# A new order of the opening events, values' groups eight turns later, turned maxima ahead of the values' projection

## The edit

START is rewritten: the first keys' projection `kk` comes ahead of the third chunk's statistics, the waves' weights `wf` ahead of the second chunk's transposition, the third and fourth chunks' transpositions ahead of more of the maxima, and of the four values' groups in it two stay, at its end. `FIRST_VALUES_AT` places the other groups of the first set in turns 0 to 5. A later set `g` has its first group at turn `16 g - 7` instead of `16 g - 15`. In the plan `mq` is entered ahead of `v`, so that in a turn that holds both TensorE turns the maxima first. The filling multiplications ahead of `rk` fall away. The tables' semaphore is split into one for cosines and one for sines, and waits that the old order had made needless are put in place.

```diff
--- before.py
+++ after.py
@@ -77,15 +77,17 @@
 
 
 START = [
-    ("lv", 0), ("wh", 0), ("wl", 0), ("ln", 0), ("xt", 0), ("lv", 1), ("xl", 0), ("ln", 1), ("f3", 0), ("lv", 2), ("rk", 0, 0), ("kk", 0, 0),
-    ("xt", 1), ("ln", 2), ("wf",), ("qp", 0), ("xl", 1), ("fe",), ("qs", 0), ("lv", 3), ("kf", 0, 0), ("qh", 0), ("ql", 0), ("f3", 1),
-    ("rk", 0, 1), ("kk", 0, 1), ("kn", 0, 0), *mx_events(0, 0, 0), ("f3", 2), ("f3", 3), ("xt", 2), ("ln", 3), ("kf", 0, 1), ("xl", 2), *mx_events(0, 0, 1),
-    ("rk", 0, 2), ("kk", 0, 2), ("kn", 0, 1), ("gx",), *mx_events(0, 1, 0), ("xt", 3), ("vw",), ("vl",), ("kf", 0, 2), ("xl", 3), *mx_events(0, 1, 1),
-    ("rk", 0, 3), ("kk", 0, 3), ("kn", 0, 2), *mx_events(0, 2, 0), ("kf", 0, 3), *mx_events(0, 2, 1), ("wh", 1), ("wl", 1), ("v", 0, 0), ("kn", 0, 3),
-    *mx_events(0, 3, 0), ("v", 0, 1), *mx_events(0, 3, 1), ("v", 0, 2), ("v", 0, 3), ("kk", 1, 0), ("me", 0), ("mq", 0), ("qp", 1),
+    ("lv", 0), ("wh", 0), ("wl", 0), ("ln", 0), ("xt", 0), ("lv", 1), ("f3", 0), ("xl", 0), ("ln", 1), ("kk", 0, 0), ("lv", 2),
+    ("rk", 0, 0), ("wf",), ("xt", 1), ("qp", 0), ("xl", 1), ("fe",), ("ln", 2), ("lv", 3), ("kf", 0, 0), ("qs", 0), ("kk", 0, 1),
+    ("rk", 0, 1), ("qh", 0), ("f3", 1), ("xt", 2), *mx_events(0, 0, 0), ("xl", 2), ("kn", 0, 0), ("ln", 3), *mx_events(0, 0, 1),
+    ("rk", 0, 2), ("kk", 0, 2), ("f3", 2), ("kf", 0, 1), ("vw",), ("xt", 3), *mx_events(0, 1, 0), ("kf", 0, 2), ("xl", 3), ("kn", 0, 1),
+    ("wh", 1), *mx_events(0, 2, 0), ("ql", 0), ("rk", 0, 3), ("kk", 0, 3), ("vl",), ("f3", 3), *mx_events(0, 1, 1), ("wl", 1),
+    ("kf", 0, 3), *mx_events(0, 2, 1), ("kn", 0, 2), *mx_events(0, 3, 0), ("gx",), ("kn", 0, 3), *mx_events(0, 3, 1), ("me", 0),
+    ("kk", 1, 0), ("v", 0, 1), ("qp", 1), ("mq", 0), ("v", 0, 0),
 ]
 
-WARM = {("xt", 0): 32, ("rk", 0, 0): 4}
+
+WARM = {("xt", 0): 32}
 
 
 
@@ -98,7 +100,9 @@
 MAX_AT = ((-8, 0, 0), (-7, 0, 1), (-6, 1, 0), (-5, 1, 1), (-4, 2, 0), (-3, 2, 1), (-2, 3, 0), (-1, 3, 1))
 FIRST_MAX_AT = ((-7, 0, 0), (-6, 0, 1), (-5, 1, 0), (-5, 1, 1), (-4, 2, 0), (-3, 2, 1), (-2, 3, 0), (-1, 3, 1))
 MAX_TURNED_AT = -1
-FIRST_VALUES_AT = (0, 0, 0, 0, 0, 1, 3, 5)
+FIRST_VALUES_AT = (0, 0, 0, 1, 1, 3, 3, 5)
+
+VALUES_AT = 1 - TURNS
 DEN_AT, PROJ_AT = TURNS + 2, TURNS + 3
 EXPERT_AT = {("gh",): 44, ("gl",): 44, ("lt",): 56, ("rank", 0): 56, ("rank", 1): 56,
              ("hd",): 57, ("rank", 2): 57, ("rank", 3): 57, ("ct",): 59, ("ex", 0, 0): 59, ("ex", 0, 1): 61, ("ex", 1, 0): 61, ("ex", 1, 1): 61}
@@ -152,11 +156,10 @@
             at(full, b + (KEYS_AT, FIRST_KEYS_AT)[p == 1][c], "kk", p, c)
     for p in range(1, PAIRS):
         at(cols, TURNS * p + MAX_TURNED_AT, "me", p)
+        at(full, TURNS * p + MAX_TURNED_AT, "mq", p)
     for g in range(PAIRS // GROUP):
         for s in range(BLOCKS // V_BLOCKS[g]):
-            at(full, GROUP * TURNS * (g - 1) + 1 + s * V_BLOCKS[g] // 2 * 2 if g else FIRST_VALUES_AT[s], "v", g, s)
-    for p in range(1, PAIRS):
-        at(full, TURNS * p + MAX_TURNED_AT, "mq", p)
+            at(full, GROUP * TURNS * g + VALUES_AT + s * V_BLOCKS[g] // 2 * 2 if g else FIRST_VALUES_AT[s], "v", g, s)
     for ev, t in EXPERT_AT.items():
         at(full, t, *ev)
 
@@ -258,7 +261,7 @@
         k_banks = [bank(f"k_bank{i}") for i in range(2)]
         ring = [bank(f"ring{i}") for i in range(RING_SLOTS)]
 
-        x_here, tables_here, four_here = ([sem(f"{n}{c}") for c in range(CHUNKS)] for n in ("x_here", "tables_here", "four_here"))
+        x_here, cos_here, sin_here, four_here = ([sem(f"{n}{c}") for c in range(CHUNKS)] for n in ("x_here", "cos_here", "sin_here", "four_here"))
         w_here, wv_here, wf_here, swapped_here = sem("w_here"), sem("wv_here"), sem("wf_here"), sem("swapped_here")
         ident_here, gate_here, route_here = sem("ident_here"), sem("gate_here"), sem("route_here")
         down_here, acc_here, wo_here, out_there = sem("down_here"), sem("acc_here"), sem("wo_here"), sem("out_there")
@@ -339,8 +342,8 @@
                 return slice(CHUNK * c, CHUNK * (c + 1))
 
             def load_tables(c):
-                load(cos[:, cols(c)], cos_in[:, cols(c)], tables_here[c])
-                load(sin[:, cols(c)], sin_in[:, cols(c)], tables_here[c])
+                load(cos[:, cols(c)], cos_in[:, cols(c)], cos_here[c])
+                load(sin[:, cols(c)], sin_in[:, cols(c)], sin_here[c])
 
             def load_x(c):
                 load(x[:, PER * c:PER * (c + 1), :], x_in[:, PER * c:PER * (c + 1), :], x_here[c])
@@ -499,8 +502,7 @@
                                      xh[:, 0:OWN], xl[:, 0:OWN])
                 elif kind == "rk":
                     _, p, c = ev
-                    if c == 0:
-                        pe.wait_ge(wl_done, 1)
+                    pe.wait_ge(wl_done, 1)
                     wait_read(pe, ("xt", c))
                     w, at = slice(P * RK, P * (RK + 1)), slice(CHUNK * c, CHUNK * (c + 1))
                     last = three(to[:, :], wh[p % 2][:, w], wl[p % 2][:, w], xh[:, at], xl[:, at])
@@ -512,9 +514,8 @@
                         last = three(to[:, OWN * j:OWN * (j + 1)], wh[s][:, w], wl[s][:, w], xh[:, 0:OWN], xl[:, 0:OWN])
                 elif kind == "v":
                     _, g, s = ev
-                    if g == 0 and s == 0:
+                    if g == 0:
                         pe.wait_ge(wvl_done, 1)
-                    if g == 0 and s % 2 == 0:
                         wait_read(pe, ("xt", s // 2))
                     wide = GROUP * P + (EXPERTS if g == LAST_GROUP else 0)
                     w = slice(GROUP * P * g, GROUP * P * g + wide)
@@ -596,8 +597,10 @@
                     _, p, c = ev
                     n = CHUNKS * p + c
                     w, at = slice(P * K, P * (K + 1)), slice(CHUNK * c, CHUNK * (c + 1))
-                    if p and c == 0:
+                    if c == 0:
                         pe.wait_ge(wl_done, p + 1)
+                    if p == 0:
+                        wait_read(pe, ("xt", c))
                     if n >= 2:
                         wait_low(pe, n - 2)
                     three(k_banks[n % 2][:, :], wh[p % 2][:, w], wl[p % 2][:, w], xh[:, at], xl[:, at]).then_inc(k_filled, 1)
@@ -842,7 +845,7 @@
                 elif kind == "rk":
                     _, p, c = ev
                     at = slice(CHUNK * c, CHUNK * (c + 1))
-                    dve.wait_ge(tables_here[c], 32)
+                    dve.wait_ge(sin_here[c], 16)
                     if c >= 2:
                         dve.wait_ge(k_waved, c - 1)
                     dve.tensor_tensor(k_turns[c % 2][:, :], to[:, :], sin[:, at], ALU.mult).then_inc(emptied["dve"], 1)
@@ -851,6 +854,8 @@
                     n = CHUNKS * p + c
                     at, k = slice(CHUNK * c, CHUNK * (c + 1)), k_banks[n % 2][:, :]
                     dve.wait_ge(k_filled, n + 1)
+                    if p == 0:
+                        dve.wait_ge(cos_here[c], 16)
                     if p:
                         if n == CHUNKS:
                             dve.wait_ge(swapped_here, 16)
@@ -875,6 +880,9 @@
                     p = ev[1]
                     if p:
                         dve.wait_ge(q_low_done, p)
+                    else:
+                        dve.wait_ge(cos_here[0], 16)
+                        dve.wait_ge(sin_here[0], 16)
                     dve.tensor_tensor(q_turn[:, :], to[:, OWN:2 * OWN], sin[:, 0:OWN], ALU.mult)
                     dve.tensor_tensor(q_sum[:, :], to[:, 0:OWN], cos[:, 0:OWN], ALU.mult).then_inc(emptied["dve"], 1)
                 elif kind == "mx":
```

## The computation

```python
xn = _layernorm(x)                              # x: (1, 2048, 128)
q, k, v = split(xn @ w_qkv.T)                   # 16 heads of 64
fenc = fourier @ w_fproj.T + b_fproj
q = q * cos + rotate_half(q) * sin + fenc
k = k * cos + rotate_half(k) * sin + fenc
attn = softmax(einsum('bhid,bhjd->bhij', q, k) * 64 ** -0.5)
a = einsum('bhij,bhjd->bhid', attn, v) @ w_out.T + b_out
# experts: the two best of softmax(xn @ w_router.T), with a capacity,
# weights made to sum to 1, silu(xn @ w_gate.T) @ w_down[e].T
return x + a + experts
```

## Where the time went without the edit

| what | value |
|---|---|
| time, median of 3 runs (lowest to highest) | 302.12 us (298.34 to 324.21) |
| time of the profiled execution | 299.58 us |
| its span, slowest core (all cores) | 297.7 us (288.5 to 297.7) |
| TensorE busy (PE) | 270.4 us, 91% |
| VectorE busy (DVE) | 202.8 us, 68% |
| GpSimd busy (POOL) | 164.1 us, 55% |
| ScalarE busy (ACT) | 132.7 us, 45% |
| chain of waits, by engine | PE 73%, DVE 11%, ACT 5%, issue 5%, DMA 4% |

### Profiler output for the unedited kernel

How to read it: one execution, slowest core, us unless ns; L and a number is a source line. 1 busy time by engine, 2 the same in 40 slices (tenths; PEclk the granted TensorE clock), 3 DMA queues, 4 the chain that set the end, 5 groups by cost and what they waited for, 6 DMA issues and landing times.

```text
span 297.7 us, 6284 instructions; the slowest of 8 cores (288.5 to 297.7 us)
## 1 busy us (share of the span) xinstructions
PE 270.4 (91%) x2414; PEld 201.5 (68%) x2414; DVE 202.8 (68%) x418; ACT 132.7 (45%) x237; POOL 164.1 (55%) x103
## 2 busy tenths in 40 slices
PE   8757889789999999999999999989999998798995
PEld 8534557667767777777777777767777665565554
DVE  3645675576858895887687677767776786249482
ACT  2454644435644464355535553455355533341211
POOL 0123311466756885688568847784788567600610
PEclk9968999799999999999999999999999999788899
DMA  5996002511243121112111311131112111000000
GB/s 114 252 267 214 2 1 62 143 26 37 62 100 127 35 67 35 37 37 70 29 35 39 86 24 32 30 85 23 29 37 54 26 36 32 0 2 0 0 2 18
DMA packets 10428, 17.19 MB, mean 58 GB/s; under 512 B 2486, under 2 KB 4120, under 8 KB 10144
## 3 DMA queue, kind: packets, MB, share of 16 engines
q1 hardware_dynamic: 10400, 16.81, 22.3%
HBM read 9.33 MB, written 0.13 MB: 32 GB/s over the span
## 4 chain that ended last, share of the span: by engine, by line
PE 73%; DVE 11%; ACT 5%; issue 5%; DMA 4%; SPq 2%; DVEq 0%; ACTq 0%
PE ring L404 22%; PE oT L404 20%; PE scores_at L404 20%; PE k_bank L404 11%; DMA probs<-in_x 3%; DVE mparts L884 3%; DVE acc L928 2%; DVE k_bank L867 1%; ACT kh L690 1%; ACT probs L668 1%; SPq L336 1%; DVE cos L787 1%; DVE kl L873 1%; DMA k_turn<-k_sin 1%; SPq L383 1%
## 5 line engine op out<-in xcount | busy, mean ns | idle before, releaser
L323 POOL TENSOR_TENSOR sums<-sums,probs 128x1024 f32<-128x1024 f32 x45 | 107.1, 2381 | 57.9 <-ACT probs L630 42.5
L884 DVE TENSOR_REDUCE mparts<-ring 128x1 f32<-128x512 f32 x128 | 82.5, 686 | 48.1 <-PE ring L404 47.2
L630 ACT ACTIVATE probs<-scores_at 128x1024 f32<-128x1024 f32 x64 | 65.9, 1030 | 91.6 <-PE scores_at L404 81.7
L404 PE MATMUL oT<-probs,v 128*64 128x256 f32 x512 | 64.2, 393 | 0.0
L404 PEld LDWEIGHTS oT<-probs,v 128*64 128x64 f32 x512 | 34.5, 139 | 21.8 <-issue 7.8
L404 PE MATMUL scores_at<-qh,kh 64*128 64x256 f32 x256 | 42.7, 326 | 5.1 <-issue 4.2
L404 PEld LDWEIGHTS scores_at<-qh,kh 64*128 64x128 f32 x256 | 25.0, 187 | 19.4 <-issue 16.6
L404 PE MATMUL scores_at<-ql,kh 64*128 64x256 f32 x256 | 37.1, 281 | 0.0
L404 PE MATMUL scores_at<-qh,kl 64*128 64x256 f32 x256 | 37.0, 280 | 0.0
L404 PE MATMUL scores_at<-mq,share 64*128 64x256 f32 x256 | 36.9, 279 | 0.0
L690 ACT CAST kh<-k_bank 128x512 fp32r<-128x512 f32 x32 | 18.8, 586 | 32.9 <-DVE k_bank L867 31.0
(11 more groups left out here) (130 smaller groups left out, 423.9 us busy)
## 6 DMA issues: line engine op xcount, KB each, us to landing
k_turn<-k_sin SPq DMA_DIRECT2D x112, 64.0 KB, 2.1
w_raw<-in_w SPq DMA_DIRECT2D x6, 192.0 KB, 2.6
probs<-in_x SPq DMA_DIRECT2D x4, 256.0 KB, 7.6
cos<-in_cos SPq DMA_DIRECT2D x4, 256.0 KB, 7.4
sin<-in_sin SPq DMA_DIRECT2D x4, 256.0 KB, 9.6
swapped<-in_swapped SPq DMA_DIRECT2D x1, 1024.0 KB, 12.7
wd<-in_wd SPq DMA_DIRECT2D x1, 1024.0 KB, 5.9
probs<-in_four SPq DMA_DIRECT2D x4, 196.0 KB
```

Of the source, the lines that this page charges most:

```text
L323: eng.tensor_tensor(to, to if n > 1 else old, new, ALU.add).then_inc(summed, 1)
L404: return pe.matmul(o, l, r, start=start, stop=stop, skip_group_check=True)
L630: act.activation(probs[:, t % SLOTS, :, :, :].rearrange("p a b c -> p (a b c)"), scores_at[:, :, :].rearrange("p a b -> p (a b)"), ACT.Exp ...
L884: dve.tensor_reduce(mparts[:, OWN_BLOCKS * h + i_q, c:c + 1], to[:, :], AX.X, ALU.max).then_inc(emptied["dve"], 1)
```

## Timing with the edit

Change in run time: -3.7%.

The change made the kernel faster: 289.81 us (median of 4 runs, 287.80 to 290.62) against 301.57 us (median of 4 runs), a ratio of 0.963, 95% interval 0.953 to 0.974. Some executions run in a slower state, in which cores of one die show a lower granted clock (in one further down two cores show 0.87, and it took 310.22 us); the medians keep them and the ratios leave them out. The profiled execution took 289.32 us. Its span is 287.5 us on core 4, the slowest (282.1 to 287.5 us); the mean of the eight spans fell from 293.8 to 284.2 us, by 9.6 us.

A forecast was written before the change was run, and what follows sets the result against it. TensorE was taken to bound the kernel from the first scores on, sharing a chain with loads, VectorE and ScalarE before. Terms of 3.5, 1.5 and 1.5 us, 6.5 off about 300.5, gave 294; predicted 294.5 us, 289.5 to 300 in 8 of 10.

The forecast's parts named there:

- The opening, forecast 3.5 us: Before the first scores: the new order nearly removes TensorE's 2.9 us wait for the waves' weights; 3.5 us taken in all.
- The wait for the waves' weights: Opening: TensorE stands 2.9 us until ScalarE and VectorE prepare them behind the third chunk's normalisation; should nearly vanish.
- the named reason why they might not: Opening: some of the rest will wait for the tables and VectorE's maxima instead; no separate size given.
- a higher clock behind the long wait: Opening, 20 to 30 us: granted clock of 0.78 follows the idle stretch, worth up to 2.2 us at full clock.
- The values' groups that left the opening give nothing: Opening: two of four groups leave, 0.85 us each; they return in the turns and give nothing by themselves.
- The pairs' boundaries, forecast 1.5 us: Seven boundaries: scores wait 4.2 us behind the turned maxima's copy; the values' group covers it, 1.5 us taken.
- the new wait: Pairs' boundaries: with maxima ahead of values, TensorE may instead wait for the widened maxima; only 1.5 of 4.2 us taken.
- the forecast's rival: Opening only trades waits; widening stalls seven boundaries about 0.7 us each, 5 us in all: 305 us; slower by over 2% 0.08.
- The values' groups in later turns, forecast 1.5 us: About 3 us of TensorE work moves from turns 1-7 to 49-55, some 1.9 us of it free there; 1.5 us taken.

## Afterwards

### Why the forecast had the direction right and its three terms wrong in size

The forecast was 294.5 us, with 289.5 to 300 us as its range; the kernel took 289.81 us. From the 300.5 us that the forecast started from, that was to be 6 us less (its terms add up to 6.5); the time fell by 11.8 us, from 301.57 us, nearly twice as much, and the result lies inside the range by 0.3 us only. The opening and the values' groups were taken too small and the boundaries too large, so that one miss covered a part of the others: that is luck.

The main cause of the outcome is in two halves that do not depend on each other. The new order of the opening lets TensorE reach the first scores 6.0 us earlier, counted from its first key projection (34.4 to 28.4 us, mean of the cores). The values' groups in later turns shorten turns 0 to 7 and 32 to 39 and cost little where they arrive. Each half alone, the other undone, gave the ratio 0.977 (0.969 to 0.985); together they gave 0.963 (0.953 to 0.974).

| what the kernel had | opening, us | turns 0 to 7 | turns 32 to 39 | turns 48 to 55 | mean span |
|---|---|---|---|---|---|
| neither (before) | 34.4 | 35.0 | 30.4 | 28.4 | 293.8 |
| both (after) | 28.4 | 32.9 | 28.9 | 29.0 | 284.2 |
| the new opening alone | 28.9 | 34.8 | 30.5 | 28.3 | 289.9 |
| the later turns alone | 35.2 | 32.3 | 28.9 | 28.9 | 289.9 |
| both, waves' weights late again | 31.0 | 33.4 | 28.8 | 28.9 | 287.5 |
| both, third chunk late again | 31.1 | 32.4 | 28.8 | 28.9 | 286.6 |
| both, two more groups in the opening | 29.1 | 31.4 | 28.9 | 29.0 | 283.2 |
| both, turned maxima behind values | 27.7 | 33.1 | 28.8 | 28.7 | 284.8 |

**The opening, forecast 3.5 us.** Too small: it gave 6.0 us. For a fair comparison the two values' groups that left it come off, which the forecast had set at nothing because they return in the turns; with these two put back the opening took 29.1 us, 5.3 us less than before. The wait for the waves' weights was found and priced well: with the weights alone put late again the second chunk came 2.5 us later and the opening was 2.5 us longer. Missed was a second wait of the same kind. TensorE waited for ScalarE's copy of the third chunk's rest, because that chunk was transposed behind the first maxima. With the third chunk alone put back there the opening was 2.7 us longer. The old profile had shown it in its list of waits, on the slowest core (1.5 us of it for the third chunk, 1.1 us for the fourth):

```profile
PE ring L404 <- ACT xl L649: 2.6, 2, 1.5
```

Of the waits the forecast priced only the largest. But in an opening where each chunk passes TensorE, ScalarE and VectorE in turn, such waits add up; VectorE's maxima, the named reason why they might not, did not absorb them in either test. The last stretch, from the fourth key projection to the first scores, fell by 1.6 us (11.4 to 9.8); 1.1 us of it are the two groups, as with them back it took 10.9 us. These parts, 2.5, 2.7 and 1.1 us, already make up the whole, so that little is left for the split semaphore of the tables and the filling multiplications, which were not put back alone.

The forecast also counted on a higher clock behind the long wait, worth up to 2.2 us on the slowest core. Little of that came: the cores stood at half clock for 3.8 us of the opening in the mean before and for 2.7 us after.

**The values' groups that left the opening give nothing.** Right: with two of them put back in the opening, turns 0 to 7 were 1.4 us shorter, and the kernel took 287.27 us, no slower than with them outside. A group costs 0.71 us there, not the 0.85 us of the forecast, which read the distance where a group's first multiplication took 0.39 us instead of 0.28 us.

**The pairs' boundaries, forecast 1.5 us.** Too large: the new order of turned maxima and values gave about 0.5 us. With that order alone undone turns 8 to 55 took 175.3 us instead of 174.7, and the time was 289.36 us, against 289.81 us. TensorE's wait ahead of the scores fell from 4.2 to 0.5 us as forecast, but its wait for the widened maxima rose from 2.1 us (the line below, core 7 before) to 4.4 us.

```profile
PE ring L404 <- ACT mwide L709: 2.1, 2, 1.6
```

One boundary shows the trade, on core 5 in turns 24 to 31 before and 32 to 39 after:

```profile
PE scores_at L404 <- issue: 0.6, 1, 0.6
```

```profile
PE ring L407 <- ACT mwide L712: 0.5, 1, 0.5
```

The values' projection can cover the widening of the maxima, for which their turning waits, or the copy of the turned maxima, for which the scores wait; it covers one of the two in either order. The forecast had left 2.7 of the 4.2 us for the new wait, and its size was about right (2.3 us more); but only about 0.5 us of the difference between the sums shows in the turns. The 5 us that the forecast's rival feared from the widening did not come.

**The values' groups in later turns, forecast 1.5 us.** Too small. That about 3 us would leave turns 1 to 7 was right: with the later turns alone, turns 0 to 7 fell by 2.7 us. That much of what arrives in turns 49 to 55 would be free was right too: turns 48 to 55 rose by 0.5 us there, and by 0.6 us with both halves. The two windows that hold turns 48 to 55 on core 5, before and then after (stretch, length, the busy time of the engines, TensorE's first, and right behind them the granted clock), show the idle time being filled:

```profile
226.00:254.00 28.00, 23.94 (x247) 16.92 (x247) 18.97 (x35) 10.80 (x16) 18.17 (x9) 1.00 0.11 25
```

```profile
217.80:246.70 28.90, 26.87 (x271) 20.03 (x271) 19.11 (x35) 13.68 (x31) 18.42 (x9) 1.00 0.12 27
```

2.9 us more work on TensorE stand in 0.9 us more time there. Missed were turns 32 to 39, 1.5 us shorter, at full clock throughout. They used to hold the first half of the last set of values, whose sixteen groups are single blocks with the router's columns beside them and take two copies of ScalarE each; now they hold the third set, and the last set has moved to turns 41 to 55. Turns 32 to 39 and 40 to 47 with the last set took 29.8 to 30.4 us, a stretch of eight turns from turn 16 on with another set 28.8 to 28.9 us, so the dear set now lies partly where TensorE had time. On core 5 before, turns 32 to 39 took 30.1 us and turns 24 to 31 28.8 us; of these 1.3 us TensorE was busy for 0.4 us more, waited 0.4 us for the copies of the router's columns, and 0.4 us more ahead of the scores. Why it is dearer was not isolated by a run.

**The clock as a rival.** Core 5 had full clock from the start into the last turns in both kernels, and its opening still fell from 32.9 to 27.5 us. Over all cores the mean granted clock rose from 0.982 to 0.987. Span times granted clock is an estimate of the time at full clock, which takes all time for TensorE's: its mean over the cores fell from 288.4 to 280.7 us, 7.7 of the 9.6 us by which the mean span fell. So the clock helped, and is not the main cause. On the slowest core, which sets the time, it weighs more: 297.7 us at 0.965 before and 287.5 us at 0.976 after make 287.3 and 280.6 us by the same estimate, 6.7 of 10.2 us. The Trainium skill, page "TensorE: Matmul & The Clock Gate", section "Wait — 56ns, not 53.3ns?", gives the distance of back-to-back multiplications of 512 columns as 426.7 ns at 1.2 GHz and 215.7 ns at 2.4 GHz. On core 4 of the kernel after, neighbours started 0.43 us apart at half clock (13.67 and 14.10 us), which agrees, and 0.23 us at full clock (25.05 and 25.28 us), which is some 7% more and is the distance that holds here.

**What stays open.** The two halves' mean spans fell by 3.9 us each, together 7.8 of 9.6 us. The clock closes that gap: by the estimate of the time at full clock the new opening alone gave 4.3 us and the later turns alone 3.3 us, together 7.6 of 7.7 us. It does the same for turns 0 to 7, which fell by some 0.7 us more than the number of groups in them explains: before, seven cores stood at half clock for 3.4 to 6.8 us of these turns, after, three cores for 3.4 us, and on core 5, at full clock in both, they fell by 1.7 us, against 1.4 us for two groups. Why the half-clock stretches became rarer there was not isolated.

### What to carry to other kernels

In a stretch where one chunk of data passes several engines in turn, each wait of the busiest engine is time, and small ones add up: list them all, and see for each what stood ahead of its producer in that engine's order. A gain from reordering two events at a boundary is to be priced with the wait that the other order was hiding (here 3.7 us less in one wait, 2.3 us more in the other, 0.5 us in time). Work that can't be removed is best moved to turns in which the busiest engine waits for something else: 2.9 us of work cost 0.9 us there.

### What the hardware showed beside

The first input landed at different times on the cores of one execution, and in the kernel after the cores where it came late were the slowest. VectorE's first instruction on it in the kernel after, core 4 and then core 5 (the bracket is the idle time before):

```profile
6.30 0.87 DVE L758 BATCH_NORM_STATS2 bn<-probs 128x6 f32<-128x128 f32 x4 [5.43 <-DMA probs<-in_x]
```

```profile
4.23 0.87 DVE L758 BATCH_NORM_STATS2 bn<-probs 128x6 f32<-128x128 f32 x4 [3.36 <-DMA probs<-in_x]
```

Core 2 had it at 6.27 us as well; cores 4 and 2 ended last, at 287.5 and 286.3 us, and the other six, whose first chunk landed by 5.2 us, took 282.1 to 285.1 us. On core 4 TensorE then stood idle for 3.7 us, and the granted clock of 10 to 20 us was 0.66, and its first exponential came at 43.0 us against 39.7 us of core 5: 2.1 us of a late load had grown to 3.3 us. Late input and the slowest core go together in all six profiled executions with the new opening or a variant of it: on the slowest core VectorE started on the input at 5.9 us or later, on most others at 5.5 us or earlier. In the two with the old opening the slowest core was not a late one (core 7 of the kernel before had it at 4.44 us).
